# Idle matmuls of the identity on TensorE, global attention's first front one step earlier, and one index load on another queue

**Trace summary.** The page is one execution under the profiler, slowest core; times in us unless marked ns, Lnnn a source line. Parts: engine busy times, 40 slices in busy tenths (PEclk is TensorE's granted clock), DMA queues, the critical chain, the costliest instruction groups (busy, mean ns, idle before and its releaser), DMA issues.

```text
span 660.5 us, 14407 instructions
## 1 busy us (share of the span) xinstructions
PE 580.5 (88%) x5382; PEld 342.9 (52%) x5382; DVE 516.8 (78%) x919; ACT 366.4 (55%) x586; POOL 300.6 (46%) x254
## 2 busy tenths in 40 slices
PE   3667988899999999999999978887999989998994
PEld 2335555566766766666667647542223224464442
DVE  5886787998888798898888954788777776677883
ACT  0234363577567566574775773422575667744882
POOL 4455453656355545545563841432020002162786
PEclk9879798999999999999999999996799999999998
DMA  8303000101010101001010117070958325315441
GB/s 265 92 17 121 18 18 17 26 17 26 18 34 9 34 18 26 18 18 26 17 27 18 34 39 169 1 147 20 220 176 214 98 96 178 101 45 121 68 50 11
DMA packets 33297, 44.03 MB, mean 67 GB/s; under 512 B 9248, under 2 KB 24652, under 8 KB 32460
## 3 DMA queue, kind: packets, MB, share of 16 engines
q1 hardware_dynamic: 29260, 40.99, 23.8%
q0 software_dynamic: 3968, 2.12, 2.5%
HBM read 27.54 MB, written 8.41 MB: 54 GB/s over the span
## 4 chain that ended last, share of the span: by engine, by line
PE 65%; DVE 16%; ACT 7%; issue 6%; POOL 4%; DMA 0%; DVEq 0%; POOLq 0%; ACTq 0%
PE ps L1570 5%; PE ps L1617 5%; PE ps L1648 4%; PE ps L1518 4%; PE ps L1555 4%; PE ps L1503 4%; PE ps L1626 4%; PE ps L1589 4%; PE ps L1509 3%; PE ps L1504 3%; PE ps L1753 3%; PE ps L1840 3%; DVE mneg L1307 3%; PE ps L1545 2%; ACT region_r L911 2%
## 5 line engine op out<-in xcount | busy, mean ns | idle before, releaser
L675 POOL TENSOR_TENSOR rnorm<-ssum_c,neg_half 128x16 f32<-128x16 f32 x32 | 94.7, 2960 | 102.2 <-DVE ssum_c L1078 100.8
L683 POOL TENSOR_TENSOR region_r<-region_b,region_w 128x512 f32<-128x512 f32 x60 | 77.8, 1318 | 45.2 <-DVE region_b L1083 44.8
L1307 DVE TENSOR_REDUCE mneg<-ps 128x2 f32<-128x1024 f32 x64 | 77.3, 1221 | 18.7 <-PE ps L1737 17.6
L911 ACT ACTIVATE region_r<-ps 128x1024 f32<-128x1024 f32 x64 | 63.2, 1024 | 34.6 <-PE ps L1753 34.5
L804 ACT ACTIVATE region_w<-ps 128x1024 f32<-128x1024 f32 x32 | 32.8, 1026 | 58.8 <-PE ps L1504 57.7
L1617 PE MATMUL ps<-region_w 128*114 128x512 f32 x96 | 46.3, 604 | 6.9 <-ACT region_w L821 6.9
L1503 PE MATMUL ps<-region_w,hT 128*128 128x512 f32 x64 | 38.1, 679 | 14.6 <-DVE region_b L1083 13.5
L780 ACT ACT_TABLE_LOAD x39 | 50.0, 1283 | 1.4 <-PEq L1987 0.7
L640 POOL TENSOR_TENSOR var_eps<-mv,eps 128x4 f32<-128x4 f32 x20 | 4.4, 222 | 98.4 <-DVE mv L1020 98.4
L767 POOL DMA_INDIRECT out<-region_r x24 | 38.1, 1586 | 18.7 <-DMA out<-xr 11.5
L1083 DVE TENSOR_TENSOR region_b<-ps,rnorm 128x1024 f32<-128x1024 f32 x32 | 39.1, 1222 | 8.4 <-POOL rnorm L675 7.5
(11 more groups left out here) (287 smaller groups left out, 1423.2 us busy)
## 6 DMA issues: line engine op xcount, KB each, us to landing
region_w<-in_wx SPq DMA_DIRECT2D x16, 768.0 KB, 4.7
region_b<-region_w SPq DMA_DIRECT2D x56, 130.0 KB, 2.3
parts_dram<-region_b SPq DMA_DIRECT2D x6, 384.0 KB, 2.6
xs_dram<-region_w SPq DMA_DIRECT2D x1, 1548.0 KB, 6.8
region_w<-in_wqkv SPq DMA_DIRECT2D x2, 768.0 KB, 8.9
pts<-xs_dram SPq DMA_DIRECT2D x24, 64.0 KB, 2.0
region_w<-parts_dram SPq DMA_DIRECT2D x3, 384.0 KB, 6.7
region_b<-parts_dram SPq DMA_DIRECT2D x3, 384.0 KB, 7.3
```

Source lines behind the costliest of these rows:

```text
L675: g.tensor_tensor(rnorm[:, :], ssum_c[n % 2][:, :], neg_half[:, :], ALU.pow).then_inc(S["rnormed"], 1)
L683: g.tensor_tensor(dst, src, tab, ALU.mult).then_inc(S["rot_bb"], 1)
L911: act_(dst, bank(l1_bank[what, b, i], of=2), ACT.Exp).then_inc(T["ex"], 1)
L1307: d.tensor_reduce(mneg[b % 2][:, 2 * i:2 * i + 2], bank(l1_bank[what, b, i], of=2) .rearrange("p (q t) -> p q t", q=2), AX.X, ALU.max, neg ...
```

**Timings so far.**

- median of three executions: 663.17 us (659.15, 663.17, 841.28)
- the profiled execution: 662.36 us, span 660.5 us
- mean granted TensorE clock: 0.964 of full
- TensorE matmul busy: 580.5 us, 88%
- VectorE busy: 516.8 us, 78%
- ScalarE busy: 366.4 us, 55%
- GpSimd busy: 300.6 us, 46%

**Task.**

```python
x = L0_attn_inputs                                   # (4, 512, 128)
x = x + recurrence(_layernorm(x), A, BC)             # h = h * A + x_t, then @ BC
y = _layernorm(x)
for l in range(2):                                   # local attention, window 64, 8 heads of 64
    h = shift_token(y); q, k, v = split(h @ wqkv[l])
    q, k = rotary_xpos(l2norm(q) * qs, l2norm(k) * ksc)
    y = y + local_attention(q, k, v) @ wo[l]
    h = _layernorm(shift_token(y)) * lg + lb
    a, g = split(h @ w1[l] + b1); y = y + (a * gelu(g)) @ w2[l] + b2
x = x + y
xn = _layernorm(x) * gamma + beta                    # global attention, 8 heads of 16
p = softmax(q @ k.T / sqrt(16)); x = x + sum_over_heads(p @ v)
h = _layernorm(x)                                    # shared expert and the top-1 routed expert
x = x + swiglu(h, shared) + swiglu(h * sigmoid(top logit), routed[argmax(h @ gate)])
```

**Patch.** Three things are changed. First, TensorE gets matmuls whose result nobody reads: the identity times itself, in f32 (`keep_busy`, 128 columns each) or bf16 (`keep_busy_b`, 512 columns each), at named places of the step list. Secondly, the steps of global attention's first stream are laid one turn of the loop earlier, four `max` steps are put into turns 30 and 31, and DRAIN_MAX goes from 8 to 13; the banks of these steps are assigned anew. Thirdly, the load of the row numbers (`row_ids`) goes from SyncE's queue to ScalarE's, and the stores of the last two streams go behind the fourth row load and not the eighth.

```diff
--- before.py
+++ after.py
@@ -39,7 +39,7 @@
 
 RUNS = ((0, 0, 0, 3), (3, 0, 1, 2), (5, 0, 2, 1))
 LEAD = 22
-DRAIN_MAX = 8
+DRAIN_MAX = 13
 KS = PARTS * DK
 NSH = 3
 
@@ -283,7 +283,7 @@
 
 
             n = BATCH * 16
-            early = {9: (("val", 1),), 8: (("stat", 2),), 10: (("apply", 2),), 14: (("pre", 2),), 16: (("qk", 2),),
+            early = {13: (("stat", 2), ("val", 1)), 14: (("apply", 2),), 15: (("pre", 2),), 16: (("qk", 2),),
                      17: (("val", 2),), 18: (("split", 2),), 20: (("load", 2),)}
             late = {1: (("stat", 3),), 3: (("apply", 3),), 6: (("pre", 3),), 8: (("qk", 3),), 9: (("split", 3),), 13: (("load", 3),), 17: (("val", 3),),
                     43: (("rstat", 0), ("rstat", 1)), 44: (("rapply", 0),), 45: (("rapply", 1),), 47: (("rpre", 0),), 48: (("rpre", 1),),
@@ -347,7 +347,20 @@
             def of(count, *items):
                 return [(what, n) for what, n in items if 0 <= n < count]
 
+            last_steps = {
+                28: [("probs", 28), ("v", 31), ("ssq", 31), ("y_att", 6), ("vals", 28), ("heads", 29), ("shift", 6), *l1("pre"),
+                     ("rotsum", 30), ("norm", 31), ("masks", 29), ("scores", 29), ("oT", 28), *l1("qk"), ("rot", 31), ("wo", 28)],
+                29: [("probs", 29), ("ff_stats", 6), *l1("split"), ("vals", 29), ("heads", 30), ("rotsum", 31), ("ff_rstd", 6),
+                     ("masks", 30), ("scores", 30), ("oT", 29), ("to_gelu", 16), ("up", 16), ("up", 17), ("to_exp", 17),
+                     ("wo", 29), *l1("load"), ("ff_apply", 6)],
+                30: [("probs", 30), ("vals", 30), ("heads", 31), ("hnT", 6), ("masks", 31), ("scores", 31), ("oT", 30),
+                     ("down", 5), *l1("max"), ("wo", 30), *l1("wv")],
+                31: [("probs", 31), *l1("max", i=1), ("to_gelu", 18), *l1("stat", b=1), ("vals", 31), *l1("max", i=2),
+                     ("up", 18), ("base", 6), ("oT", 31), *l1("max", i=3), ("up", 19), ("wo", 31)]}
             for i in range(NTILES):
+                if i in last_steps:
+                    yield from last_steps[i]
+                    continue
                 t, k = i % NT, i // NT - 1
                 up = {3: HC * k, 0: HC * (k - 1) + 1, 1: HC * (k - 1) + 2, 2: -1}[t]
                 yield from of(NTILES, ("probs", i))
@@ -356,9 +369,8 @@
                 yield from early.get(i, ())
                 if t == 0:
                     yield from of(BLOCKS, ("y_att", k))
-                yield from l1({27: "stat", 28: "apply"}.get(i))
-                if i == NTILES - 1:
-                    yield from l1("stat", b=1)
+                if i == 27:
+                    yield from l1("stat")
                 if t == 1:
                     yield from of(BLOCKS, ("ff_stats", k))
                 filled = i >= 2 * NT - 1
@@ -373,7 +385,6 @@
                 if t == 3:
                     yield from of(BLOCKS, ("stream", k + 3))
                 yield from fronts.get(i, ())
-                yield from l1(*{28: ("pre",), 29: ("split", "load"), 30: ("wv",)}.get(i, ()))
                 yield from of(NTILES, ("rotsum", i + 2))
                 if t == 1:
                     yield from of(BLOCKS, ("ff_rstd", k))
@@ -386,45 +397,43 @@
                 if filled:
                     yield from of(NTILES, ("masks", i + 1))
                 yield from of(NTILES, ("scores", i + 1))
-                if i < NTILES - 1:
-                    yield from of(BLOCKS * HC, ("to_exp", up))
+                yield from of(BLOCKS * HC, ("to_exp", up))
                 yield from of(NTILES, ("oT", i), ("qk", i + 4))
-                if i == NTILES - 1:
-                    yield "up", HC * k + 1
                 yield "wo", i
                 if t == 1:
                     yield from of(BLOCKS, ("ff_apply", k))
-                if i == 28:
-                    yield from l1("qk")
                 yield from of(NTILES, ("rot", i + 3))
+                if i == 27:
+                    yield from l1("apply")
                 yield from behind.get(i, ())
             b, m = BLOCKS - 1, HC * BLOCKS
             yield "y_att", b
-            yield from l1("max")
+            yield from l1("max", i=4)
             yield from l1("zero")
             yield "shift", b
             yield from l1("zero", b=1)
             yield from (("ff_stats", b), ("ff_rstd", b))
             yield from l1("apply", b=1)
             yield from (("up", m - 4), ("ff_apply", b))
-            yield from l1("max", i=1)
+            yield from l1("max", i=5)
             yield from l1("pre", b=1)
             yield "hnT", b
             yield from l1("qk", b=1)
             yield from l1("sums")
-            yield from l1("max", i=2)
+            yield from l1("max", i=6)
             yield from l1("split", b=1)
             yield "down", b - 1
-            yield from l1("max", i=3)
+            yield from l1("max", i=7)
             yield from (("base", b), ("up", m - 3))
             yield from l1("val")
-            yield from l1("max", i=4)
+            yield from l1("max", i=8)
             yield "up", m - 2
             yield from l1("load", b=1)
-            yield from l1("max", i=5)
+            yield from l1("max", i=9)
             yield from (("up", m - 1), ("to_exp", m - 1))
-            yield from l1("max", i=6)
-            yield from l1("max", i=7)
+            yield from l1("max", i=10)
+            yield from l1("max", i=11)
+            yield from l1("max", i=12)
             yield "down", b
 
         ln_no, ln_applied = {}, []
@@ -432,7 +441,7 @@
         for what, n in layer_steps():
             if what == "l1":
                 what, n, i = n
-                l1_bank[what, n, i] = {"pre": 2, "val": 2, "qk": 6 if n else 0}.get(what, 6 if i == 7 else 4)
+                l1_bank[what, n, i] = {"pre": 2, "val": 2, "qk": 6 if n else 0}.get(what, {0: 0, 1: 6, 2: 0, 12: 6}.get(i, 4))
             if what in ("fstat", "nstat", "ff_stats", "stat"):
                 ln_no[what, n] = len(ln_no)
             if what in ("fapply", "napply", "ff_apply", "apply"):
@@ -459,7 +468,7 @@
 
         def up_bank(m):
 
-            return {1: 0, 3: 0, 5: 0}.get(HC * BLOCKS - m, 6)
+            return {1: 0, 3: 0, 5: 0, 7: 0}.get(HC * BLOCKS - m, 6)
 
         def down_bank(k):
             return 6 if k < BLOCKS - 2 else 3
@@ -611,11 +620,9 @@
             sp.wait_ge(M["scattered"], 16 * TILES)
             for j in range(ROWS_AHEAD):
                 load_rows(j)
-                if j == 2:
-                    sp.dma_start(row_ids, xs_dram[:, P:ROW].bitcast(U32).rearrange("(j p) c -> p (j c)", p=P),
-                                 allow_slow_non_contiguous=True).then_inc(M["ids_in"], 16)
-            for b in range(2, BATCH):
-                store(b)
+                if j == AHEAD - 1:
+                    for b in range(2, BATCH):
+                        store(b)
             for j in range(PAIRS - ROWS_AHEAD):
                 sp.wait_ge(M["xT_mm"], j + 1)
                 load_rows(j + ROWS_AHEAD)
@@ -983,6 +990,9 @@
                 need(a, M["y_mm"], j - 1)
                 act_(actT[j % 2], bank(4 + j % 2)[:, 0:INTER], ACT.Copy).then_inc(M["actT_sb"], 1)
 
+            a.wait_ge(M["scattered"], 16 * TILES)
+            a.dma_start(row_ids, xs_dram[:, P:ROW].bitcast(U32).rearrange("(j p) c -> p (j c)", p=P),
+                        allow_slow_non_contiguous=True).then_inc(M["ids_in"], 16)
             tokens_sb(0)
             tokens_sb(1)
             gate_sb(0)
@@ -1460,6 +1470,20 @@
                     pe.wait_ge(semaphore, count)
                 for n in banks:
                     readers[n] = until
+
+            def keep_busy(n, count, until=None):
+
+                if until is not None:
+                    pe.wait_ge(*until)
+                claim((n,))
+                for _ in range(count):
+                    mm(bank(n, P), ident[:, :], ident[:, :], start=True, stop=True, skip_group_check=True)
+
+            def keep_busy_b(n, count):
+                claim((n,))
+                for _ in range(count):
+                    mm(bank(n).rearrange("p (t c) -> p t c", t=NT), ident_b[:, :],
+                       ident_b[:, :].unsqueeze(1).to_broadcast([P, NT, P]), start=True, stop=True, skip_group_check=True)
 
             def front_T(b):
                 claim((scan_bank(b),), (S["scanned"], b + 1))
@@ -1783,7 +1807,18 @@
                                           start=True, stop=True)
                     last.then_inc(T["sel_mm"], 1)
 
+            keep_busy(4, 14)
             for what, n in layer_steps():
+                if (what, n) == ("stream", 0):
+                    keep_busy(4, 12)
+                if (what, n) in (("qk", 2), ("qk", 3)):
+                    keep_busy(3, 14)
+                if what == "qk" and 4 <= n < 3 + 2 * NT:
+                    keep_busy(7, 3)
+                if what == "l1" and n[0] == "max" and n[2] > 8:
+                    keep_busy_b(2, 3)
```

(6 more changed lines are left out.)

**After the run.** The edit saved 0.64% of the run time.

| | before | after |
|---|---|---|
| median of 20 executions | 661.31 us | 657.25 us |
| lowest and highest | 658.64, 841.28 us | 652.82, 661.77 us |
| profiled execution | 662.36 us, span 660.5 us | 653.41 us, span 651.5 us |
| mean granted TensorE clock, profiled | 0.964 | 0.987 |

The ratio is 0.9936, with a 95% interval from 0.992 to 0.9953: 0.64% or 4.2 us faster. The change does help, by less than half of the 9.7 us that were forecast. The two profiled executions differ by 9.0 us, twice the measured gain. The execution profiled after the change is the second fastest of 20, so the pair of profiles shows more than the change is worth.

What follows compares the result with a forecast made beforehand. It took VectorE and TensorE, often at the lower clock, to bound early turns, VectorE's reductions and slow TensorE the drain, TensorE the experts. 663.2 - 3.5 - 3 - 3 = 653.7 us; predicted 653.5 us, range 646 to 660 us.

Steps and rivals of the forecast that it cites:

- The early stretches: First turns of the local layers: matmuls added in TensorE's waits hold the clock, 4.5 us less 1 us.
- two slow tiles: Tiles at 42 and 69 us whose query and key projections ran at 1.2 GHz, some 2 us lost for each.
- idle matmuls that outlast the wait: In the early stretches, added matmuls running longer than the wait they fill: 1 us taken off the gain.
- strongest way to no gain: Idle matmuls run slow and delay true ones, moved maxima stall TensorE in turns 30 and 31: about 665 us.
- The order: Five maxima, 5.8 us of VectorE, leave the drain and mostly fit at 400 to 420 us: 3 us gain.
- The second stream's load: In global attention, this load must arrive earlier once the maxima move; counted within the 3 us, no size of its own.
- The clock at the drain: Where global attention's maxima are drained: projection 0.9, value matmuls 0.9, probability matmuls about 1.5 us; 3 us gain.
- The queue: Row numbers' load, off the chain because TensorE paces the routed experts: no gain.

**Why the forecast had the right sign and twice the size.**

The names used here: the early idle matmuls are those at the start and before projections 2 to 10; those at the drain stand from the tenth maximum to global attention's first `probs`. A maximum is two matmuls on TensorE and one reduction on VectorE. A turn starts with its tile's output transposes, and the drain runs from the last feed-forward `down` of the local layers to the transposes of global attention's fourth stream.

**The main cause.** Most of the gain comes from the idle matmuls, but only with the new order. With the new order and no idle matmul the ratio was 0.9987 (0.997 to 1.0004), some 0.9 us, which is not clear of the noise. With the order and one set of idle matmuls it was 0.9962 (0.9942 to 0.9982; the early set) and 0.9953 (0.9928 to 0.9978; the set at the drain), 2.5 and 3.1 us; timed side by side, the order with the early set was 2.6 us faster than the order alone (657.37 against 659.94 us). With both it was 0.9936 (0.992 to 0.9953) and, timed again, 0.9963 (0.9942 to 0.9984), 4.2 and 2.4 us: the second set adds nothing that the timings can tell, whichever it is. The early set in the old order gave 1.0001 (0.9978 to 1.0023). The gain stayed at less than half of the forecast because each part gave less than its price: the idle matmuls took TensorE's time too, one slow tile that they were to win back was there in a single profile, and the moved maxima lengthened the stretch that they were moved to.

**The early stretches: 3.5 us forecast.** The forecast read two slow tiles from one profile, at 42 and at 69 us, priced each at 2 us, and took both as what idle matmuls would win back. The first was sound: turn 0 starts 2.4 us earlier (50.15 against 52.52 us), and as early with the 26 idle matmuls at the start left out (50.42 us), so it is those before projections 2 and 3 that do it. They stand in the wait itself. TensorE's timeline of the old kernel, where it waits 4.99 us and then projects at the lower clock, and of the changed one:

```profile
42.41 2.08 PE L1503 MATMUL ps<-region_w,hT 128*128 128x512 f32 x2 [4.99 <-DVE region_b L1083]
...
37.19 3.39 PE L1480 MATMUL ps<-ident 128*128 128x128 f32 x28
41.97 1.13 PE L1527 MATMUL ps<-region_w,hT 128*128 128x512 f32 x2 [1.39 <-DVE region_b L1093]
```

The second was, as far as eleven profiles show, an accident of that one execution; the old kernel as it was has only this one profile. Between turns 0 and 2 it took 27.69 us, and all ten others took 24.7 to 25.2 us, three of them without a single early idle matmul, one of these the old kernel with some extra VectorE work. In the changed kernel without early ones the very same projection took 1.12 us, after the same wait of 0.60 us, with no idle matmul near it. TensorE's timeline of the old kernel, then of that one:

```profile
68.75 2.08 PE L1503 MATMUL ps<-region_w,hT 128*128 128x512 f32 x2 [0.60 <-DVE region_b L1083]
...
67.51 1.12 PE L1602 MATMUL ps<-ident,region_r 128*128 128x128 f32 x4
69.23 1.12 PE L1527 MATMUL ps<-region_w,hT 128*128 128x512 f32 x2 [0.60 <-DVE region_b L1093]
```

That accident is 2.5 us of the 9.0 us between the two first profiles.

**What the early idle matmuls cost.** The forecast took off 1 us for idle matmuls that outlast the wait. Without them turns 2 to 7 took 61.2 to 61.4 us in four profiles. With them they took 60.9 to 61.0 us in three, and 63.2, 63.2 and 63.9 us in three others; with twice as many 65.1 us. So 2 us are lost in half of the profiled executions, which is most of what turn 0 had gained. At one turn where it happens, TensorE waits before the masks and the scores, the clock is 0.57 in the 4 us behind the first of these waits, and the idle matmuls come behind both waits and ahead of a projection that waits for nothing: the three of them took 1.38 us in place of 0.83 us. From the start of the scores to that projection it is 3.80 us, against 2.19 us with them at the full clock and 1.53 us without them: 0.66 us are the idle matmuls' own and 1.61 us the clock. Without them the clock fell to 0.79 and 0.78 at 104 to 112 us in one profile and turns 2 to 7 still took 61.36 us. The likely reason is that these idle matmuls stand one step behind the wait in which TensorE is idle, so that they cannot keep the clock up in it and leave the true work less slack behind it; none was moved into the wait to try it. The forecast's strongest way to no gain named idle matmuls that run slow and delay the true ones, and that holds for these turns; its other half, moved maxima that stall TensorE, is the next part.

**The order: 3 us forecast, about 1 us found.** Five maxima were taken out of the drain, worth 5.8 us of VectorE, and the forecast expected most to fit into VectorE's idle time at 400 to 420 us. It named the sharing of TensorE as a cost and gave it no size, and its 3 us has no sum behind it. VectorE did take them (16.4 us busy in place of 10.7), and the drain got 3.5 us shorter with the new order and no idle matmuls (37.3 to 33.8 us). But the stretch in front, from turn 27 to the last `down`, got 2.4 us longer (68.13 to 70.52 us). TensorE is busy 59.8 us of it in place of 58.1, since each moved maximum brings two matmuls with it, and it waits 0.7 us more in all, with one wait of 1.97 us for VectorE's reductions before the last `down`. Idle time of VectorE was not idle time of TensorE, which is on the chain there. The second stream's load, named as a risk, was not the limit: no DMA is on the chain of the changed kernel from 436 to 470 us. The first stream's load is on the chain, at 390 to 400 us for 9.45 us, and TensorE waits 0.47 us for it before the first maximum.

**The clock at the drain: 3 us forecast.** With idle matmuls there, the drain took 31.6 us in four profiles and 29.95 us in the other two, against 33.8 us in the two with the new order and none there: 2.2 or 3.8 us back. The 31.6 us go with a clock of 0.83 at 450 to 460 us and the 29.95 us with 1.00. In front of the last `down` they cost 1.3 us more (70.5 to 70.8 against 71.8 to 72.1 us, once 72.8). The net is 0.8 or 2.5 us: the price of slow matmuls was about right, the cost of the idle ones was left out. The timings do not confirm the net: with the idle matmuls at the drain left out the kernel took 657.37 us, and the whole change beside it 658.24 us, a difference within the noise.

**The queue: nothing forecast, nothing found.** From the fourth stream's transposes to the routed experts all profiles took 129.4 to 129.5 us, and from there to the end 56.1 to 56.8 us with the old queue and 55.9 to 56.6 us with the new one. The queue was not changed alone.

**The sum.** Order 1.0, drain 0.8 to 2.5, early ones 0.8 (turn 0 less the loss in turns 2 to 7, with 0.4 us between turns 7 and 27) to 3.0 us give 2.6 to 6.5 us, and the two timings gave 4.2 and 2.4 us. The whole 9.0 us between the first two profiles is the best case, 6.5 us, and the 2.5 us that the old kernel's profiled execution had lost by itself. The likeliest time, 653.5 us, was the best case of the changed kernel and not its median, and that the first profiled execution took 653.41 us is luck. The forecast also started from 663.2 us, a median of three, where twenty gave 661.3; this hid 1.9 us of the error: by the medians the gain was off by 5.6 us and the time by 3.8 us. The range of 646 to 660 us held the median by its upper part, with every term of the sum too large.

**Open.** What decides in which stretch the clock falls is not shown. Extra VectorE work at 8.7 us did not bring the low clock in turns 2 to 7; for the drain the profiles are too few. The Trainium skill ("TensorE: Matmul & The Clock Gate", Part 1, "What's actually happening") states that the monitor which sets the clock runs freely and does not start anew with a kernel, so that the number of slow matmuls varies from run to run; the two profiles of one kernel here, 60.96 and 63.21 us for the same turns, agree with it and do not prove it. Nor does the sum explain why the early idle matmuls gave nothing in the old order (eight of eleven executions at 660.0 to 664.3 us, the slowest above all 34 of the old kernel beside them) and 2.6 us in the new one (657.37 against 659.94 us), or why the two sets together did not give more than either.

**What to carry to other kernels.**

Put work that keeps a clock up into the wait itself, at the very step where the engine waits: here the idle matmuls in a wait of 5 us won 2.4 us. Count what such work costs when the clock falls all the same: those one step behind a wait went with a loss of 2 us in half of the profiles. That they would do better in the wait was not tried. Compare stretches between landmarks over several profiles before pricing a slow one: one profile showed a 2.5 us loss that no other had. An idle share of one engine is room for moved work only if the engine that carries the chain has room for its part of that work and does not wait for it. Time each part of a change alone and together with the others: here neither set of idle matmuls could be priced from one comparison.

**What was not expected of the hardware.**

The same steps ran at one of two speeds: in six profiles the drain with idle matmuls took either 29.95 or 31.63 us, each within 0.02 us. Turns 7 to 27, with a granted clock of 1.00, agreed within 0.05 us among the kernels with and among those without early idle matmuls.

VectorE sometimes stands for 2 us at 8.7 us, in the middle of the second stream's normalisation. In four of the nine profiles without the added work four operations took 3.06 or so in place of 1.11 us, with and without idle matmuls. Both profiles with the added work have it as well, in the first two of the added operations. This is VectorE's timeline of the second profile of the changed kernel:

```profile
6.78 1.11 DVE L1037 TENSOR_SCALAR y<-xr,mv,rstd 128x128 f32<-128x128 f32 x4 [0.43 <-POOL rstd L649]
8.10 3.06 DVE L1037 TENSOR_SCALAR y<-xr,mv,rstd 128x128 f32<-128x128 f32 x4 [0.21 <-POOL rstd L649]
```

The DMA share was 0.9 to 1.0 then in all profiles, with the pause or without. Its cause was not tried.
